# First stage of a fused attention and expert layer: other order of the loads, first tile in pieces

**Profile.** One profiled execution on the slowest core, in us unless ns is written; L12 is line 12 of the kernel. 1 busy time (PEld: TensorE's weight loads), 2 busy tenths in 40 slices (PEclk: granted clock), 3 DMA queues, 4 the chain that ended last, 5 costly groups with the idle time before them and its releaser, 6 DMA issues.

```text
span 1438.0 us, 26145 instructions; the slowest of 8 cores (1423.0 to 1438.0 us)
## 1 busy us (share of the span) xinstructions
PE 1305.9 (91%) x8256; PEld 762.5 (53%) x8256; DVE 760.5 (53%) x1600; ACT 572.4 (40%) x1217; POOL 338.5 (24%) x667
## 2 busy tenths in 40 slices
PE   2799999999999999999999989983876799999997
PEld 2664664665666566566566546652433344444443
DVE  4755546546545654654655566553462345444444
ACT  2444555545555554554554555552331011011010
POOL 2113212212222222221221222121115032223212
PEclk9999999999999999999999999996898899999999
DMA  8909768978878977987987899659769365574633
GB/s 202 310 31 131 120 104 138 130 110 125 130 106 111 143 124 105 143 120 104 138 121 114 128 136 130 111 91 115 113 107 210 61 167 132 125 160 136 152 88 132
DMA packets 378405, 185.28 MB, mean 129 GB/s; under 512 B 329376, under 2 KB 363680, under 8 KB 376096
## 3 DMA queue, kind: packets, MB, share of 16 engines
q1 hardware_dynamic: 322448, 96.51, 40.5%
q0 software_dynamic: 55824, 87.10, 33.9%
HBM read 116.99 MB, written 24.64 MB: 98 GB/s over the span
## 4 chain that ended last, share of the span: by engine, by line
PE 76%; DMA 10%; DVE 5%; issue 4%; ACT 3%; SPq 1%; POOL 1%; DVEq 0%; ACTq 0%; POOLq 0%
PE acc L361 26%; PE acc L350 13%; PE sc L423 13%; PE sc L381 7%; PE acc L398 7%; DMA pT<-pbig 5%; PE sc L440 4%; DVE negm L551 2%; DMA wvp<-wv 2%; ACT pbig L710 2%; PE acc L460 2%; PE sc L460 2%; DMA xst<-x 2%; DMA gT<-gb 1%; DVE bst L527 1%
## 5 line engine op out<-in xcount | busy, mean ns | idle before, releaser
L361 PE MATMUL acc<-xnT,wqk 128*128 128x512 bf16 x2048 | 464.1, 380 | 2.8 <-ACT zs L698 2.4
L551 DVE TENSOR_REDUCE negm<-sc 128x1 f32<-128x1024 f32 (+7 forms) x256 | 241.7, 985 | 230.8 <-PE sc L381 212.7
L361 PEld LDWEIGHTS acc<-xnT,wqk 128*128 128x128 bf16 x2048 | 196.4, 98 | 222.7 <-issue 6.8
L710 ACT ACTIVATE pbig<-sc,nmx 128x1024 bf16<-128x1024 f32 (+7 forms) x256 | 234.9, 924 | 100.2 <-DVE nmx L554 99.6
L350 PE MATMUL acc<-wvp,xnT 128*128 128x256 bf16 x2048 | 247.7, 275 | 1.7 <-DMA wvp<-wv 1.6
L350 PEld LDWEIGHTS acc<-wvp,xnT 128*128 128x128 bf16 x2048 | 196.0, 99 | 32.4 <-issue 6.2
L423 PE MATMUL sc<-woT,zin 128*128 128x512 bf16 x900 | 204.0, 379 | 0.0
L398 PE MATMUL acc<-pT,vs 128*128 128x256 bf16 x1024 | 139.3, 282 | 57.3 <-DMA pT<-pbig 49.4
L381 PE MATMUL sc<-kT,qT 128*128 128x512 bf16 (+3 forms) x640 | 162.0, 351 | 14.2 <-ACT pbig L710 10.4
L807 POOL DMA_DIRECT2D zd<-zs x120 | 66.0, 550 | 435.0 <-ACT pbig L710 309.2
L398 PEld LDWEIGHTS acc<-pT,vs 128*128 128x128 bf16 x1024 | 101.3, 101 | 88.3 <-issue 64.2
(11 more groups left out here) (81 smaller groups left out, 1189.3 us busy)
## 6 DMA issues: line engine op xcount, KB each, us to landing
xst<-x SPq DMA_DIRECT2D x16, 1024.0 KB, 15.6
xt<-x POOLq DMA_DIRECT2D x64, 256.0 KB, 4.6
out<-xt POOLq DMA_DIRECT2D x64, 256.0 KB, 3.2
woT<-wo POOLq DMA_DIRECT2D x64, 128.0 KB, 4.3
wqk<-wq POOLq DMA_DIRECT2D x60, 128.0 KB, 4.2
zd<-zs POOLq DMA_DIRECT2D x120, 64.0 KB, 2.7
wvp<-wv POOLq DMA_DIRECT2D x56, 128.0 KB, 4.6
wqk<-wk POOLq DMA_DIRECT2D x56, 128.0 KB, 4.0
```

What stands on the lines that cost most here:

```text
L361: mm = pe.matmul(acc[b][:, 0:512], wqk[:, n % 3, dc, :], xnT[:, j, dc, :], start=(dc == 0), stop=(dc == DC-1))
L551: then_own(dve.tensor_reduce(negm[:, r, c:c+1], sc[n % 3][:, 0:min(1024, keys - 1024 * c)], axis=AX.X, op=ALU.max, negate=True))
L710: act.activation(p_rows(seq)[:, 1024*c:1024*c+w], sc[n % 3][:, 0:w], AF.Exp, bias=nmx[:, seq % 4:seq % 4 + 1], accum_out=sums[:, seq % 4, ...
```

**Starting point.**

| what | value |
|---|---|
| time, median of 3 runs | 1437.97 us (1432.07 to 1438.81) |
| the profiled execution, its own time | 1439.56 us |
| span of its slowest core (core 1) | 1438.0 us |
| spans of the 8 cores | 1423.0 to 1438.0 us |
| TensorE busy | 1305.9 us, 91% |
| VectorE, ScalarE, GpSimd busy | 53%, 40%, 24% |
| first Q times K matmul of the attention | 114.17 us after the start |

**Task.**

```python
def reference(x, W_Q, W_K, W_V, W_O, A, B, Wr, br):
    n = _layernorm(x, axis=-1)
    q = jnp.einsum('bsd,hed->bhse', n, W_Q)      # 16 heads of 128
    k = jnp.einsum('bsd,hed->bhse', n, W_K)
    v = jnp.einsum('bsd,hed->bhse', n, W_V)
    scores = jnp.einsum('bhse,bhme->bhsm', q, k) / math.sqrt(128)
    pattern = jax.nn.softmax(jnp.where(causal, -1e9, scores), axis=-1)
    z = jnp.einsum('bhsm,bhme->bhse', pattern, v)
    x = x + jnp.einsum('bhse,hde->bsd', z, W_O)
    g = _layernorm(x, axis=-1)
    # one of 8 experts of rank 64 for each row, weighted by its probability
    return x + ffn(g, A, B, Wr, br)
```

**Change tried.** The first x tile comes in four transfers of 512 columns, each with a semaphore of its own, and the moments of each piece wait for that piece alone. ScalarE runs one Identity on a single column of a constant before its loop. The load of the third x tile no longer waits for the V weights. The load of K for head 1 and that of the router's weights are issued after the scale of tile 10 instead of after that of tile 3.

```diff
@@
+        x_q = [sem(f"x_q{i}") for i in range(4)]
@@
+        idw = const("idw", [128, 1], F32, 4)
@@ vector
             def ln_stats(t):
-                dve.wait_ge(x_ld[t % 6], 16 * (t // 6 + 1))
                 if t:
+                    dve.wait_ge(x_ld[t % 6], 16 * (t // 6 + (1 if t % 6 else 0)))
                     dve.wait_ge(ln_aggr, t)
                 for q in range(4):
+                    if t == 0:
+                        dve.wait_ge(x_q[q], 16)
                     then_own(dve.bn_stats(bst[:, q, :], xst[:, t % 6, q*512:(q+1)*512]))
@@ scalar
+            act.wait_ge(c_idb, 2)
+            act.activation(idw[:], idb[:, 0:1], AF.Identity)
             for t in range(NT + 2):
                 if t < NT:
                     ln_apply(t)
@@ gpsimd
             load_first(1)
             ln_scale(2)
             ln_scale(3)
-            load_first(2)
-            pool.dma_start(out=wrT[:].rearrange("p c e -> p (c e)"), in_=wr_d).then_inc(wr_ld, 16)
             for t in range(4, NT):
                 ln_scale(t)
+                if t == 10:
+                    load_first(2)
+                    pool.dma_start(out=wrT[:].rearrange("p c e -> p (c e)"), in_=wr_d).then_inc(wr_ld, 16)
@@ sync
             def x_load(t):
-                if t == 2:
-                    sp.wait_ge(wv_ld, 16)
+                if t == 0:
+                    for q in range(4):
+                        sp.dma_start(out=xst[:, 0, q*512:(q+1)*512],
+                                     in_=x_d[0:128, q*512:(q+1)*512]).then_inc(x_q[q], 16)
+                    return
                 if t >= 6:
                     sp.wait_ge(ln_app, t - 5)
```

**After the run.** Change in run time: -0.7%.

| what | before | after |
|---|---|---|
| time, median | 1438.58 us (5 runs) | 1426.63 us (6 runs) |
| after to before | | 0.993, 95% interval 0.9902 to 0.9958 |
| spans of the 8 cores in the profiled execution | 1423.0 to 1438.0 us | 1410.2 to 1422.9 us |
| first Q times K matmul, mean of the cores | 113.0 us | 110.1 us |
| last exponential of the attention to first expert output, mean of the cores | 75.0 us | 68.1 us |

The account below looks back on a forecast made before the run. It took x's arrival to bound the first stage up to the seventh tile, then a loop through all engines; 3.2 + 3.4 = 6.6 us off 1438.0 gave 1431.4 us, with 1425.5 to 1438 holding it 8 times in 10.

Parts of the forecast that it names:

- everything behind the stage only moves with it: Behind the first stage: the loop from the eighth tile and all after it shift by how much earlier the seventh lands.
- I count nothing: First stage, tile 0: first-tile pieces and early table load shorten only that tile's way; tile 1 still lands at about 17.4 us.
- the table load: First stage, before tile 0: issuing this 1.28 us load early shortens only tile 0's way, counted as nothing.
- The sum of 6.6 us: First stage: 3.2 us of unused DMA time plus 3.4 us of K weights moved away, taken off 1438.0 us.
- the hold: Third x tile waiting, DMA share 0.68 between 10 and 20 us: 3.2 us unused, regained when x flows on.
- the K weights: Head 1's 0.52 MB load, moved out of x's way until after tile 10: saves 3.4 us, nobody waits for it.
- The way to a slower kernel: V weights land 12 us later behind four more x tiles, first V unit slips 4.5 us: about 1442.5 us; slower 0.08.

**Why the prediction was right in the time and wrong in the reason.**

The time, 1426.63 us, lies in the predicted range of 1425.5 to 1438 us, and the kernel became faster, by 0.7% rather than the forecast 0.46%. The reasons behind the number mostly do not hold, and that the time fell into the range was in the main luck: the loads to which the forecast gave 6.6 us gave no difference that could be told as the change has them, and most of the gain came from a place that the prediction did not look at.

**The main cause.** Most of the gain comes from where VectorE's stops fall in its program, not from the loads. Three semaphore waits that were long fulfilled, put at the start of VectorE's program with every load as before, gave 0.9932 (0.9907 to 0.9956) of the time; the change's loads with VectorE's program kept at its old length gave 0.9991 (0.9967 to 1.0015). The change has three more VectorE instructions than the kernel before, and VectorE stops for about 0.4 us at every 128th (at 24 to 26 of the 26 places in the kernels of the study). Near the end of the attention such a stop moved from behind the normalization of the next to last score tile to ahead of it. So the transposes of the last scores came 0.3 us later, no longer 0.5 us ahead of the loads of the experts' weights. They landed later too, and when the first transposed tile of the experts followed, 5.0 to 5.7 MB of those loads had been moved instead of 3.2 to 4.1 MB. The scores then cost TensorE 3.6 us more waiting in the mean of the cores, but the 7.7 to 13.5 us of waiting for the transposed tile, on seven of eight cores, vanished. Delaying the last transpose by hand, by 0.3 us on six cores and 0.7 us on two, with VectorE's program untouched, left no such wait on five of eight cores and 1.6 us on a sixth; in the time, 0.9972 (0.9945 to 1.0), that is not clear of noise. From the last exponential to the first expert output it took 68.1 us instead of 75.0 us, and 68.4 us with the three waits alone. That the stops are crossings from one block of code to the next is likely, not shown.

**The step that failed: that everything behind the stage only moves with it.** The prediction took the rest of the kernel as a block that the first stage shifts. It read which transfers moved and not what the change adds to an engine's instruction stream, nor that what two queues do to each other a millisecond later hangs on tenths of a microsecond: of the 13.5 us that the mean span fell, 6.9 us came between the last exponential and the first expert output, and 2.8 us in the first stage.

**The pieces: "I count nothing".** The prediction held that cutting the first tile shortens only that tile's own way. The cut made it longer: the last piece was there at 16.97 us, where the whole tile had been there at 8.24 us, since 2 KB packets took turns with the 8 KB packets of the V weights. With the tile in one transfer and all else as changed, VectorE began at 8.13 us again, and the first scores came 2.6 us earlier than with the pieces. What the prediction said of the table load stands as far as it goes: it now runs at 1.84 us, and tile 0 was not what the stage waited for in the kernel before.

**The sum of 6.6 us for the hold and the K weights.** The prediction added 3.2 us of unused DMA time, which the third tile's wait for the V weights left, and 3.4 us for the K weights that now come later. The sum was read rightly; the two terms were not measured apart. With the first tile in one transfer the seventh tile started at 41.80 instead of 48.44 us on the core that the rows came from, 6.6 us earlier, and the first scores came 5.4 us earlier in the mean of the cores; the time fell by 0.29% (0.06% to 0.51%), about 4 us. So the loads do reach the end when the first tile is left whole. The pieces took back half of it: with them the first scores came 2.8 us earlier with a wait for each piece, and 1.5 us earlier with one wait for all pieces. The DMA share between 10 and 20 us went from 0.68 to 0.93, so 2.5 of the 3.2 idle microseconds were filled.

**The way to a slower kernel**, V weights that land late behind four more x tiles, did not come: the first V unit started at 28.24 instead of 25.66 us, but behind the late first tiles; the V weights had landed by 18 us. (The prediction reckoned 3.1 us for an x tile; 68.8% of 75 us over 16 tiles is 3.2 us, which changes nothing here.)

**What stays open.** The stretch explains 6.6 of the 9.8 us that three waits gave (0.68% of 1438.8 us). The rest was not taken apart. Twenty fulfilled waits in place of three, which left the stretch long on six of eight cores, gave two times some 7 us below the kernel before, so added instructions may also shorten the time in some other way. From the start of head 14 to the last exponential the cores of one execution differ by up to 16 us, which hides it. Nor was it shown which packets decide how early the transposed tile lands.

**What to carry to other kernels.**

A gain that shows up where the change does not act is a reason to split the change: keep the instruction streams and undo the work, or add empty instructions and leave the work. Compare the two traces by milestones on every core, not only at the place of the change. And before cutting a transfer to get its first part earlier, look at what shares its DMA engines: a queue with smaller packets can get as many turns as one with larger ones, and so fewer bytes.

**What the runs showed of the hardware.**

- VectorE stops at every 128th instruction, 0.39 to 0.50 us from one start to the next at 22 of 26 places in the kernel before, and longer at the other four, the same on the two cores read; what it costs depends on what the next instruction releases. In the kernel after 24 of the 26 places have such a gap, and at the other two one of 0.48 us stands an instruction earlier.
- Two queues on the same DMA engines shared them by packets and not by bytes (128 packets of x to 112 of V weights between 8 and 15.5 us, most of x in 2 KB, V in 8 KB): the first megabyte of x took until 15.3 us instead of 6.6 us.
- A shift of 0.3 us in two transposes, beside 7.3 MB that GpSimd's queue moves in the same 50 us, went with 7 us less at the end of the attention, and TensorE's clock added to it: behind a wait of 8.97 us its 16 matmuls took 5.46 instead of 3.61 us, at a mean granted clock of 0.65 over the 10 us around them.
